# Two extra fp32 products per tile beside the router's logits

**Profiler page.** The page is one execution under the profiler, slowest core; times in us unless marked ns, Lnnn a source line. Parts: engine busy times, 40 slices in busy tenths (PEclk is TensorE's granted clock), DMA queues, the critical chain, the costliest instruction groups (busy, mean ns, idle before and its releaser), DMA issues. The chain is left out here.

```text
span 1339.1 us, 30396 instructions
## 1 busy us (share of the span) xinstructions
PE 981.0 (73%) x8471; PEld 837.6 (63%) x8472; DVE 837.0 (63%) x1746; ACT 683.2 (51%) x1874; POOL 634.6 (47%) x639
## 2 busy tenths in 40 slices
PE   1744888888676767873778995420999999999950
PEld 0533777777555555652768995310788888888850
DVE  3537666666677766768998863894444544444425
ACT  1544777777566657663446653413444444444410
POOL 2017777777676777774991000415333333333210
PEclk9876999999798889997889995555999999999985
DMA  5125555555454565552000005416111111112127
GB/s 169 53 97 141 159 161 156 163 157 160 137 149 144 149 183 163 162 159 63 2 0 0 0 0 202 151 63 232 43 48 47 47 51 48 50 47 50 35 69 246
DMA packets 76930, 139.15 MB, mean 104 GB/s; under 512 B 14504, under 2 KB 44916, under 8 KB 76696
## 3 DMA queue, kind: packets, MB, share of 16 engines
q0 software_dynamic: 24960, 69.80, 18.7%
q1 hardware_dynamic: 46778, 62.96, 14.6%
q10 hardware_dynamic: 5086, 5.18, 1.2%
HBM read 119.31 MB, written 18.58 MB: 103 GB/s over the span
## 5 line engine op out<-in xcount | busy, mean ns | idle before, releaser
L638 POOL DMA_INDIRECT rows<-table,src_i x392 | 381.0, 972 | 215.6 <-issue 110.8
L934 PE MATMUL ps_sum<-wx,sel 128*128 128x264 f32 x976 | 264.9, 418 | 71.9 <-DVE wx L708 71.0
L934 PEld LDWEIGHTS ps_sum<-wx,sel 128*128 128x128 f32 x976 | 188.0, 203 | 116.7 <-DVE wx L708 87.5
L811 ACT ACTIVATE sel<-iota_n,dst_e 128x128 f32 x488 | 155.9, 392 | 157.3 <-PE ps_sum L934 140.7
L1109 ACT ACTIVATE e_hf<-e_ps_h,e_b 128x256 f32<-128x256 f32 x256 | 100.1, 473 | 170.4 <-PE e_ps_h L1061 170.4
L708 DVE TENSOR_TENSOR wx<-rows,ps_am 128x1024 f32<-128x1024 f32 x122 | 148.3, 1216 | 49.1 <-ACT ps_am L820 47.1
L1071 PE MATMUL e_ps_y<-w,e_hh 128*128 x1024 | 169.4, 273 | 0.0
L1737 POOL DMA_INDIRECT slots<-e_y,slot_i x64 | 63.8, 997 | 209.1 <-DVE e_y L1773 199.3
L1061 PE MATMUL e_ps_h<-e_xh,w 128*128 128x256 bf16 x1024 | 159.7, 274 | 0.6 <-ACT e_hf L1109 0.6
L1139 DVE TENSOR_TENSOR e_hl<-e_hf,e_hh 128x1024 bf16<-128x1024 f32 x64 | 78.4, 1225 | 112.7 <-ACT e_hh L1114 112.7
L1071 PE MATMUL e_ps_y<-w,e_hl 128*128 x512 | 139.6, 273 | 0.0
(11 more groups left out here) (344 smaller groups left out, 1997.7 us busy)
## 6 DMA issues: line engine op xcount, KB each, us to landing
dst_all<-dst_f SPq DMA_DIRECT2D x98, 256.0 KB
r_raw<-in_L_ffn_W_dram SPq DMA_DIRECT2D x16, 1024.0 KB, 7.4
rows<-table,src_i POOLq DMA_INDIRECT x392
table<-agg SPq DMA_DIRECT2D x5, 660.0 KB, 3.4
tokens<-r_scratch SPq DMA_DIRECT2D x25, 128.0 KB, 1.8
out_dram<-acc ACTq DMA_DIRECT2D x24, 128.0 KB
acc<-in_x_dram SPq DMA_DIRECT2D x4, 640.0 KB, 9.5
got<-slots SPq DMA_DIRECT2D x2, 1280.0 KB, 15.9
```

Of the source, the lines that this page charges most:

```text
L638: nc.gpsimd.indirect_dma_start(rows[:, slot, j, :], None, k.table, bass.IndirectOffsetOnAxis(ap=k.src_i[:, j, g:g + 1], axis=0)).then_inc( ...
L811: m = nc.scalar.activation(sel[:, i % RING, j, :], k.iota_n[:, bass.ds(b * P, P)], ACT.Abs, scale=-1.0, bias=k.dst_e[:, j, bass.ds(g, 1)])
L934: m = nc.tensor.matmul(ps_sum[i % 2][:], sel[:, s, j, :], wx[:, s, j, :], start=(j == 0), stop=(j == JG - 1))
```

**Starting point.**

| what | value |
|---|---|
| median of 3 runs | 1341.42 us (1341.0 to 1343.99) |
| the profiled execution | 1340.86 us, its span 1339.1 us |
| mean granted TensorE clock in it | 0.881 |
| TensorE (PE) busy over the span | 981.0 us (73%) |
| VectorE (DVE) busy | 837.0 us (63%) |
| ScalarE (ACT) busy | 683.2 us (51%) |
| `route`, by the timeline | about 804.8 to 931 us of the span |
| first and last product of the logits | 810.7 and 849.8 us |

**Task.**

```python
x = x + gnn(xn, edge_index, ...) + mix(xn, ...)            # 3125 nodes, 256 channels
x = x + _L0_ffn_ref(_layernorm(x, axis=-1)[None], ...)[0]

def _L0_ffn_ref(x, Wr, br, ln_g, ln_b, W1, b1, W2, b2):
    logits = xt @ Wr + br                                  # (3125, 256) @ (256, 8)
    probs = jax.nn.softmax(logits, axis=-1)
    top_p, top_idx = jax.lax.top_k(probs, TOP_K)           # 2 of 8
    ...
    h = gelu(einsum('end,edh->enh', xe, W1) + b1)          # hidden 1024
    y = einsum('enh,ehd->end', h, W2) + b2
```

**Change tried.** A new PSUM tile of 128x128 is written twice per tile by a product of the identity and a matrix of ones, both fp32 and both left from the set-up. The two products stand between the transposes of tile i+1 and the logits of tile i, 24 times in all. Nothing reads that tile.

```diff
+        ps_idle = ps("r_ps_idle", [P, P])
...
+            def idle_product():
+
+                for n in range(2):
+                    nc.tensor.matmul(ps_idle[:], k.ident[:], k.ones[:], start=True, stop=True)
             turn(0, 0)
             for i in range(TILES - 1):
                 turn(i + 1, (i + 1) % 2)
+                idle_product()
                 logits(i, i % 2)
             logits(TILES - 1, (TILES - 1) % 2)
```

**Forecast.** TensorE was taken to bound the logits at clock 0.50; some 5 us before a rise, 21.7 us after it and some 2 us of waits make 28.7 us in place of 28, so 1342 us, range 1336 to 1363 us.

**Effect.** Slower: a run takes 0.60% more time than it did.

The changed kernel takes 1348.82 us in the median of 20 runs, against 1343.18 us for the kernel before, also of 20 runs: 5.6 us slower. The ratio is 1.0060 with a 95% interval of 1.0038 to 1.0082. That is 8 us, as between the means of 1350.6 and 1342.6 us, since the longer runs of the changed kernel lie far out. What stands out is the spread: the kernel before lies between 1338.18 and 1346.71 us, the changed one between 1342.92 and 1361.67 us. The profiled execution took 1346.68 us, with a span of 1344.9 us against 1339.1 before.

A forecast was written before the change was run, and what follows sets the result against it.

The forecast's parts named there:

- TensorE sets the pace of the logits, at the lower clock, and a delay moves all that follows: In the logits: TensorE 96 to 100% busy at clock 0.50, VectorE waiting 3.49 us; a later end moves nearly everything behind.
- The price of the products: In each logits tile: four added records cost 1.0 us (0.8 to 1.3), making a tile about 2.2 us at clock 0.50.
- Without a rise 1362 us: Logits with the clock unchanged: first three sets cost nothing, the other 21 add 21 us, and the kernel ends at 1362 us.
- The clock can rise with wide products: In the logits: fp32 products 128 columns wide fill about half of TensorE's time; chance of a rise two in three.
- Then some 5 us go by at 2.2 us a tile.: In the logits, if the clock rises: 2.3 tiles pass in some 5 us first, the other 19.7 take 1.1 us each.
- 28.7 us in place of 28.: Logits with a rise: some 5 us at the lower clock, 21.7 us after it, some 2 us waiting for ScalarE's casts.
- The strongest way to a faster kernel, 1336 us,: In the logits: clock rises at once on resuming, products hidden behind weight loads; 22 tiles take about 23 us, kernel 1336 us.

**Why the prediction was right in its range, and what was off in it.**

The forecast was 1342 us, in a range of 1336 to 1363, with slower by over 0.2% as the single likeliest outcome at 0.43. Measured were 1348.82 us, 5.6 us or 0.4% above the kernel before: the likeliest outcome, and 7 us above the forecast time. The range held both a clock that rises at once and one that never rises, so that the time fell inside it says little of the mechanism.

**The main cause.** The standstill is a wait of TensorE of some 7 us behind the fourth tile, until VectorE has a fifth one ready. Each of the 21 tiles behind it is dearer by 0.85 us with the added products while the clock is at the lower level (2.02 against 1.17 us), and what they buy, the higher clock, comes late and at a moment that changes from one execution to the next. In two profiles of the same kernel it came 9.5 and 29.8 us after TensorE went on, and the stage from there to the use of the logits took 31.6 and 37.9 us, against 28.4 before. The 20 runs show the same by their mean granted clock: the nine with 0.889 or more took 1342.9 to 1348.0 us, the eight with 0.883 or less 1352.7 to 1361.7. With the two products made 8 columns wide in place of 128 the clock stayed at the lower level through the profiled logits, and the kernel took 1361.25 us. With 30 more wide products in the standstill, so that the clock was up for all tiles behind it, it took 1343.34 us, the same as the kernel before, which took 1342.81 us beside it. That pair ran on another chip than the other experiments, and the changed kernel was not timed beside it.

**TensorE sets the pace of the logits, at the lower clock, and a delay moves all that follows.** Right. From the use of the logits to the end all eight profiles have 487.6 to 490.3 us.

**The price of the products.** The prediction put four records at 1.0 us and a tile at 2.2 us at the lower clock and 1.1 at the higher. Measured were 0.85, 2.02 and 1.06 us. The lower reading, 0.195 us per record, was nearer than the 0.335 of a transpose. A product 8 columns wide costs as much as one of 128. The 0.85 us is too much for the average tile: four of the 21 tiles of before took 1.73 us in place of 1.17, waiting for ScalarE, and with the products TensorE no longer waits there. With the products 8 columns wide and no rise the 21 tiles took 15.7 us longer than before, 0.75 us each.

**Without a rise 1362 us.** Right in the time, 1361.25 us with products of 8 columns, and partly by luck: 21 us were to be added and 18 were, while the 1341.42 us that they were added to were 1.7 us under what the kernel before took beside that run.

**The clock can rise with wide products.** Right, and this is what kept the loss at 5.6 us, by the medians, instead of 18.

**"Then some 5 us go by at 2.2 us a tile."** This is the step that failed: it let the clock rise 5 us after TensorE goes on, and the rise took 9.5 and 29.8 us. The nearest measured rise was that of the experts, 2.9 us after TensorE went on with wide products (940.3 to 943.2 us). Nor is the delay fixed for a mixture. With four wide products per tile the clock rose 2.8 us after TensorE began with the first tile, fell in the standstill, and rose again 9.3 us after it. With 18 or 30 products back to back in the standstill it rose 3.1, 3.6 and 5.1 us after the first of them, but TensorE had by then worked on the first tiles for 4.3 to 6.5 us without a pause; counted from there it is 9.4 to 10.1 us. So these runs don't show that unbroken wide products raise the clock sooner than a mixture does. In the Trainium skill, "TensorE: Matmul & The Clock Gate", section "What's actually happening", activity of the array releases a throttle that is otherwise on. The trace agrees as far as the wide products go: among the logits the clock rose only with them, and 44 us of narrow records back to back left it at 0.50. Each us of delay costs 0.43 to 0.47 us, so the 20 us between the two profiles are 9 us of time.

**"28.7 us in place of 28."** This was the forecast from the fifth tile to the last product. In the profile with the early rise it took 29.0 us against 28.3, nearly as forecast, but by luck, since two errors offset each other: a longer stretch at the low clock, and cheaper tiles. But the gain or loss was not passed on one to one. VectorE then needed 2.6 us more, because its small instruction took 4.05 us beside a GpSimd instruction of 4.35 us, where it took 0.18 us in an execution whose logits ended late. The prediction had no such term. In the profile of the kernel with the 30 extra products the last product ended 2.9 us sooner than before, and the same wait took 2.6 us of it back.

**The strongest way to a faster kernel, 1336 us,** asked for a rise at once. With that arranged, by the 30 extra products in the standstill, the median stayed at 1343.34 us, the lowest run at 1337.57.

**What stays open.** What decides when the clock rises among the tiles isn't settled. Nor is it shown why half the runs with 18 extra products in the standstill were slow; the run with 30 fits a clock lost in the short pause behind the 18, but it ran on another chip, with neither of the other two kernels beside it. The standstill was 12.8 us in the only profile of the kernel before (counted from VectorE's first tile to its fifth) and 13.8 to 14.4 us in all others, also where nothing was added between the first four tiles; this about 1 us was not followed up.

**What to carry to other kernels.**

Products that only keep TensorE occupied are paid at the lower clock first and repaid only after a rise, so ask when the rise comes in that mixture of narrow and wide work, and not in the densest stage of the profile. Put such products where the engine waits anyway and let them run without a pause into the work: here 30 of them took away the whole loss of 5.6 us, while two per tile left it to chance. Against the kernel without any products the gain is next to nothing: with the 30 alone it took 3.4 us less, at the edge of the noise. One profile doesn't describe such a kernel; time it often and set each run's time beside its mean granted clock.

**What was not expected of the hardware.**

- The same kernel at the same load had its clock rise 9.5 us and 29.8 us after TensorE went on; these 20 us of delay made 9 of the 19 us over which its times spread.
- With four wide products per tile the clock rose 2.8 us after TensorE began, and in the same execution, after a standstill, only 9.3 us after it went on.
- Two fp32 products lengthen a tile by the same 0.85 us at the lower clock whether they are 8 or 128 columns wide.
- The clock fell 3.3 us after TensorE's last record in the profile of before (803.4 to 806.7 us) but 1.3 us after it in the changed kernel (852.95 to 854.3 us). A pause of 1.52 us left it up in one profile (18 extra products), and in another it fell during a pause of 1.18 us behind narrow records (30 extra products and none per tile).
- A VectorE instruction of 0.18 us took 4.05 us in the three profiles in which it started 0.3 us after a GpSimd instruction on 2048 columns, and 0.18 us in the five in which it came first.
